# Head sums by accumulating float32 transposes, with more of the small subtractions and products on GpSimd

## The edit

The matmuls of `sum_heads` become accumulating float32 transposes. GpSimd takes the low halves of the second half of the projection weights (ScalarE writes their scaled float32 copy for it first), products 2 and 6 and difference 7 from VectorE, and the low halves of all four turned sums, for which ScalarE now always keeps a float32 copy. The bias of the rows moves to the head of GpSimd's list. Ten matmuls, `keep_warm`, are added on TensorE after the second sum. The feed-forward's second weight unit is loaded and prepared earlier, and the lists of all engines are put in a new order.

```diff
@@ block.sync
             for k in range(KT):
                 load_weights(k)
+            load_unit(1)
...
-            for u in range(1, ALL_UNITS):
+            for u in range(2, ALL_UNITS):
                 load_unit(u)
@@ block.gpsimd
+            def weights_low(k):
+                pool.wait_ge(wqkv_hi, KT + k + 1)
+                nc.gpsimd.tensor_tensor(wqkv[:, 1, 1, k, :], wraw[:, 1, k, :], wqkv[:, 1, 0, k, :],
+                                        ALU.subtract).then_inc(wqkv_lo_pool, 1)
             for k in range(KT):
                 x_low(k)
+            for k in range(KT):
+                weights_low(k)
             def difference(u):
-                pool.wait_ge(pool_angles_ready, 1)
+                pool.wait_ge(pool_angles_ready, POOL_DIFFERENCES.index(u) + 1)
+                ge(pool, dif_used, u - 3)
             def turned_low(rt):
-                pool.wait_ge(ot_kept, rt - TT // 2 + 1)
+                pool.wait_ge(ot_kept, rt + 1)
                 nc.gpsimd.tensor_tensor(ot[:, rt % 2, 1, :], ot32[:, rt % 2, :], ot[:, rt % 2, 0, :],
-                                        ALU.subtract).then_inc(ot_lo_pool, 1)
+                                        ALU.subtract).then_inc(ot_lo, 1)
@@ block.scalar
+            def second_weights_high(k):
+                act.wait_ge(wraw_loaded[1][k], 16)
+                nc.scalar.activation(wraw[:, 1, k, :], wraw[:, 1, k, :], ACT.Copy, scale=W_SCALE).then_inc(wraw_scaled, 1)
+                act.wait_ge(wraw_scaled, k + 1)
+                nc.scalar.activation(wqkv[:, 1, 0, k, :], wraw[:, 1, k, :], ACT.Copy).then_inc(wqkv_hi, 1)
             def turned(rt):
-                nc.scalar.activation(ot[:, rt % 2, 0, :], row_bank[rt], ACT.Copy, scale=O_SCALE).then_inc(ot_hi, 1)
-                if rt >= TT // 2:
-                    nc.scalar.activation(ot32[:, rt % 2, :], row_bank[rt], ACT.Copy, scale=O_SCALE).then_inc(ot_kept, 1)
+                nc.scalar.activation(ot[:, rt % 2, 0, :], row_bank[rt], ACT.Copy, scale=O_SCALE)
+                nc.scalar.activation(ot32[:, rt % 2, :], row_bank[rt], ACT.Copy, scale=O_SCALE).then_inc(ot_kept, 1)
@@ block.vector
                 else:
-                    own.tick(nc.vector.scalar_tensor_tensor(mine, turns, ROUND, mine, ALU.subtract, ALU.subtract))
+                    in_bank = UNITS - 1 - TT
+                    by_tile = [v.rearrange("p (t n) -> p t n", t=count) for v in (turns, mine)]
+                    own.tick(nc.vector.scalar_tensor_tensor(by_tile[1][:, :in_bank], by_tile[0][:, :in_bank], ROUND,
+                                                            by_tile[1][:, :in_bank], ALU.subtract, ALU.subtract))
+                    dve.wait_ge(dif_ready_pool, 1)
+                    nc.vector.scalar_tensor_tensor(pool_queries, by_tile[0][:, in_bank], ROUND, by_tile[1][:, in_bank],
+                                                   ALU.subtract, ALU.subtract).then_inc(pool_angles_ready, 1)
-            def turned_low(rt):
-                dve.wait_ge(ot_hi, rt + 1)
-                nc.vector.scalar_tensor_tensor(ot[:, rt % 2, 1, :], row_bank[rt], O_SCALE, ot[:, rt % 2, 0, :],
-                                               ALU.mult, ALU.subtract).then_inc(ot_lo, 1)
@@ block.tensor, sum_heads and after it
                             prod[half][:, quarter * KT + h, g, :, :].rearrange("p t d -> p (t d)"), ident,
-                            start=(g == 0), stop=(g == KV_HEADS - 1))
+                            start=(g == 0), stop=(g == KV_HEADS - 1), is_transpose=True)
+            def keep_warm(_):
+                pe.wait_ge(wo_hi, 1)
+                pe.wait_ge(dif_ready, differences_by_vector(UNITS))
+                for _ in range(WARM_UPS):
+                    nc.tensor.matmul(bank[4], wo_halves[:, 0, 0, 0:P], wo_halves[:, 0, 1, :], start=True, stop=True)
             def project_o(rt):
                 if rt == 0:
                     pe.wait_ge(wo_lo, 1)
-                if rt < TT // 2:
-                    pe.wait_ge(ot_lo, rt + 1)
-                else:
-                    pe.wait_ge(ot_kept, rt - TT // 2 + 1)
+                pe.wait_ge(ot_kept, rt + 1)
                 for a, h in HALVES:
-                    if a == 1 and rt >= TT // 2:
-                        pe.wait_ge(ot_lo_pool, rt - TT // 2 + 1)
+                    if a == 1:
+                        pe.wait_ge(ot_lo, rt + 1)
@@ the lists
-POOL_TILES = (0, 1)
-POOL_UNITS = tuple(u for u in range(UNITS) if u % TT in POOL_TILES)
+POOL_UNITS = (0, 1, 2, 4, 5)
-POOL_DIFFERENCES = (3,)
-POOL_ORDER = [("dif", 3), ("product", 0), ("product", 1), ("product", 4), ("product", 5), ("rows_bias", 0), ("rows_bias", 1),
-              ("rows_bias", 2), ("rows_bias", 3), ("wo_low", 0), ("product", 8), ("product", 9), ("product", 12), ("product", 13), ("turned_low", 2), ("turned_low", 3)]
+POOL_DIFFERENCES = (3, 7)
+POOL_ORDER = ([("rows_bias", rt) for rt in range(TT)] + [("dif", 3), ("product", 0), ("product", 1), ("product", 4), ("product", 5),
+              ("product", 2), ("product", 6), ("wo_low", 0), ("dif", 7), ("product", 8), ("turned_low", 0), ("product", 9),
+              ("turned_low", 1), ("product", 12), ("product", 13), ("turned_low", 2), ("turned_low", 3)])
...
-                [("whi", 0), ("sine", 0), ("sine", 1), ("sine", 2), ("rescore", 0), ("sine", 3), ("rescore", 1),
-                 ("square", 4), ("square", 5), ("narrow", 1), ("root", 1)] + [("wo_split", k) for k in range(KT)] + [("sine", 4),
-                 ("sine", 5), ("rescore", 4), ("turned", 0), ("sine", 6), ("rescore", 5), ("sine", 7),
-                 ("turned", 1), ("narrow", 2), ("table", ACT.Sqrt), ("spread", 0), ("spread", 1), ("deviation", 0),
-                 ("x1", 0), ("x1", 1), ("whi", 1), ("turned", 2), ("keep_high", 0), ("keep_high", 1), ("narrow", 3), ("whi", 2),
-                 ("narrow", 4), ("turned", 3), ("whi", 3), ("whi", 4), ("spread", 2)])
+                [("whi", 0), ("narrow", 1), ("sine", 0), ("sine", 1), ("sine", 2), ("rescore", 0), ("sine", 3), ("rescore", 1),
+                 ("square", 4), ("square", 5), ("root", 1), ("rescore", 2), ("whi", 1)] + [("wo_split", k) for k in range(KT)] +
+                [("sine", 4), ("sine", 5), ("rescore", 4), ("turned", 0), ("sine", 6), ("rescore", 5), ("sine", 7),
+                 ("turned", 1), ("narrow", 2), ("table", ACT.Sqrt), ("spread", 0), ("narrow", 3), ("whi", 2), ("spread", 1),
+                 ("deviation", 0), ("x1", 0), ("x1", 1), ("narrow", 4), ("turned", 2), ("turned", 3), ("keep_high", 0),
+                 ("keep_high", 1), ("whi", 3), ("whi", 4), ("spread", 2)])
...
-                [("rotate", k) for k in range(4)] + [("weights_low_1", k) for k in range(KT)] +
-                 ("scores", 0), ("scores", 1), ("value", 1), ("scores", 2), ("product", 2),
-                 ("rotate", 4), ("rotate", 5), ("scores", 3), ("product", 3),
-                 ("product", 6), ("product", 7), ("norm_inverse", 1),
-                 ("norm", 2), ("dif", 4), ("dif", 5), ("dif", 6), ("dif", 7), ("scores", 4), ("scores", 5),
-                 ("turned_low", 0), ("scores", 6), ("product", 10), ("scores", 7), ("turned_low", 1), ("product", 11), ("product", 14),
-                 ("product", 15), ("add", 0), ("add", 1), ("wlo", 0), ("ln", 0), ("dq", 1), ("dq", 2), ("wlo", 1), ("keep_low", 0),
-                 ("keep_low", 1), ("dq", 3), ("wlo", 2), ("dq", 4), ("add", 2), ("wlo", 3), ("add", 3), ("wlo", 4), ("ln", 1)])
+                [("rotate", k) for k in range(4)] +
+                [("dq", 1), ("norm_inverse", 0), ("norm", 0), ("dif", 0), ("dif", 1), ("norm", 1), ("dif", 2), ("value", 0),
+                 ("scores", 0), ("scores", 1), ("value", 1), ("scores", 2),
+                 ("rotate", 4), ("rotate", 5), ("scores", 3), ("product", 3), ("product", 7), ("norm_inverse", 1),
+                 ("norm", 2), ("dif", 4), ("dif", 5), ("dif", 6), ("scores", 4), ("scores", 5),
+                 ("scores", 6), ("product", 10), ("scores", 7), ("product", 11), ("product", 14),
+                 ("product", 15), ("wlo", 0), ("wlo", 1), ("add", 0), ("dq", 2), ("add", 1), ("ln", 0), ("dq", 3), ("wlo", 2),
+                 ("dq", 4), ("keep_low", 0), ("keep_low", 1), ("wlo", 3), ("add", 2), ("wlo", 4), ("add", 3), ("ln", 1)])
...
-                 ("directions", 4), ("turn_norms", 1), ("sum", 0), ("sum", 1), ("project_o", 0), ("project_o", 1),
-                 ("sum", 2), ("turn_x1", 0), ("turn_x1", 1), ("sum", 3), ("project_o", 2), ("project_o", 3)])
+                 ("directions", 4), ("turn_norms", 1), ("sum", 0), ("sum", 1), ("keep_warm", 0), ("project_o", 0), ("project_o", 1),
+                 ("sum", 2), ("sum", 3), ("turn_x1", 0), ("turn_x1", 1), ("project_o", 2), ("project_o", 3)])
```

More of the change, by code:

```diff
@@ L279, in build @@
         wqkv_hi, wqkv_lo = sem("wqkv_hi"), sem("wqkv_lo")
+        wraw_scaled, wqkv_lo_pool = sem("wraw_scaled"), sem("wqkv_lo_pool")
         prepared = sem("prepared")
@@ L292, in build @@
```

(41 more changed lines are left out.)

## The computation

```python
q, k, v = (x @ W.T + b)                  # 16, 8 and 8 heads of 32; q and k get the rotary turn
k, v = repeat(k, 2), repeat(v, 2)
phi(y) = concat(sin(p), cos(p)) / sqrt(32)   with p = (y / max(|y|, 1e-6)) @ rand_matrix.T   # 16 directions
kv  = einsum('bhsf,bhsd->bsfd', phi(k), v)   # summed over heads, token by token
out = einsum('bhsf,bsfd->bhsd', phi(q), kv)
out = out.reshape(b, s, 512) @ Wo.T + bo     # heads before tokens: rows of 512 mix 16 tokens of one head
x = layernorm(x + out)
gate, up = x @ Wg.T, x @ Wu.T            # Wg, Wu, Wd: 4-bit codes times a scale for each 32 inputs
x = layernorm(x + (gelu_tanh(gate) * up) @ Wd.T)
```

## Where the time went without the edit

| what | value |
|---|---|
| time, median of 2 runs | 376.99 us (375.2 to 378.78) |
| time of the profiled execution | 375.49 us |
| span of its slowest core (core 5) | 373.6 us |
| span of the core with the highest clock (core 2) | 345.0 us, mean granted clock 0.996 |
| mean granted clock of the cores 0, 1, 4, 5, 6, 7 | 0.911 to 0.917 |
| mean granted clock of the cores 2, 3 | 0.996, 0.993 |
| PE busy, core 5 | 363.6 us (97%) |
| DVE busy | 308.7 us (83%) |
| ACT busy | 191.6 us (51%) |
| POOL busy | 34.1 us (9%) |
| share of PE in the chain that ended last | 80% |

### Its profile

One profiled execution on the slowest core, in us unless ns is written; L12 is line 12 of the kernel. 1 busy time (PEld: TensorE's weight loads), 2 busy tenths in 40 slices (PEclk: granted clock), 3 DMA queues, 4 the chain that ended last, 5 costly groups with the idle time before them and its releaser, 6 DMA issues.

```text
span 373.6 us, 5266 instructions; the slowest of 8 cores (345.0 to 373.6 us)
## 1 busy us (share of the span) xinstructions
PE 363.6 (97%) x1890; PEld 203.3 (54%) x1890; DVE 308.7 (83%) x626; ACT 191.6 (51%) x306; POOL 34.1 (9%) x24
## 2 busy tenths in 40 slices
PE   7999999999999999999999999999999999999992
PEld 2368499699676444444444444444444444456770
DVE  1699897587579867969696999999999999998575
ACT  2676877354565533435253556535565554544345
POOL 1402985201100000000000000000000000000000
PEclk9999868888888888888889999999999999999998
DMA  7991100023013311313131332333322333330003
GB/s 187 282 313 64 32 0 2 0 81 117 2 28 114 113 56 58 112 56 114 58 112 56 114 112 79 97 108 112 114 78 101 107 120 108 109 84 3 0 2 112
DMA packets 17545, 32.86 MB, mean 88 GB/s; under 512 B 1904, under 2 KB 2288, under 8 KB 17392
## 3 DMA queue, kind: packets, MB, share of 16 engines
q1 hardware_dynamic: 16944, 31.48, 27.3%
q10 hardware_dynamic: 576, 1.05, 0.9%
HBM read 31.48 MB, written 1.05 MB: 87 GB/s over the span
## 4 chain that ended last, share of the span: by engine, by line
PE 80%; DVE 10%; issue 5%; DMA 2%; ACT 2%; SPq 0%; ACTq 0%
PE bank L1058 38%; PE bank L1068 18%; PE bank L1026 10%; PE bank L1043 3%; PE bank L1007 3%; DVE weights L856 3%; PE bank L947 2%; DMA zone_a<-xblk 2%; PE bank L979 2%; PE bank L967 1%; DVE zone_c L903 1%; PE bank L956 1%; DVE zone_d L873 1%; DVE zone_c L894 1%; DVE fp_bits L849 1%
## 5 line engine op out<-in xcount | busy, mean ns | idle before, releaser
L1058 PE MATMUL bank<-x_transposed,zone_a 128*128 128x512 f16 (+1 forms) x384 | 69.5, 340 | 0.6 <-DVE zone_c L907 0.6
L1058 PE MATMUL bank<-x_transposed,weights 128*128 128x512 f16 (+1 forms) x360 | 69.0, 353 | 0.0
L856 DVE SCALAR_TENSOR_TENSOR weights<-fp_bits,scale_ring 128x1024 f32<-128x1024 fp8e5 x48 | 58.4, 1216 | 0.2
L1058 PEld LDWEIGHTS bank<-x_transposed,zone_a 128*128 128x128 f16 x384 | 38.5, 101 | 31.0 <-issue 16.2
L1058 PEld LDWEIGHTS bank<-x_transposed,weights 128*128 128x128 f16 x360 | 37.1, 103 | 30.6 <-issue 4.9
L514 ACT ACTIVATE zone_c<-bank 128x512 f32<-128x512 f32 (+1 forms) x39 | 20.1, 515 | 64.8 <-PE bank L1058 64.7
L1058 PE MATMUL bank<-x_transposed,zone_b 128*128 128x512 f16 x192 | 46.3, 402 | 0.0
L873 DVE TENSOR_TENSOR zone_d<-zone_c,zone_d 128x512 f16<-128x512 f32 (+1 forms) x39 | 23.1, 593 | 23.9 <-ACT zone_d L560 23.9
L560 ACT ACTIVATE zone_d<-zone_c 128x512 f16<-128x512 f32 (+1 forms) x39 | 21.4, 550 | 33.1 <-DVE zone_c L907 33.1
L1068 PE MATMUL bank<-weights,zone_d 128*128 128x512 f16 x144 | 35.9, 398 | 0.0
L1068 PE MATMUL bank<-zone_a,zone_d 128*128 128x512 f16 x144 | 35.8, 398 | 0.0
(11 more groups left out here) (115 smaller groups left out, 481.7 us busy)
## 6 DMA issues: line engine op xcount, KB each, us to landing
code_ring<-codes SPq DMA_DIRECT2D x48, 256.0 KB, 2.9
scale_ring<-scales SPq DMA_DIRECT2D x48, 256.0 KB, 2.7
zone_a<-wqkv ACTq DMA_DIRECT2D x4, 256.0 KB, 9.4
zone_a<-xblk SPq DMA_DIRECT2D x4, 256.0 KB, 8.9
zone_a<-wqkv SPq DMA_DIRECT2D x4, 256.0 KB, 9.5
rows<-x_rows SPq DMA_DIRECT2D x1, 1024.0 KB, 16.5
wo_rows<-wo SPq DMA_DIRECT2D x1, 1024.0 KB, 18.4
out<-rows SPq DMA_DIRECT2D x4, 256.0 KB, 2.1
```

The costliest lines, as they stand in the source:

```text
L856: nc.vector.scalar_tensor_tensor(by_nibble(two(W32, u, UW)), by_nibble(two(BITS, u, UW).bitcast(F8)), FP4_BITS * FFN_SCALE, two(SCL, u, UC ...
L1058: last = nc.tensor.matmul(ps[:, lo:hi], hidden_weight(c, m, kt, a, nt), xt[:, h, kt, lo:hi], start=(kt == 0 and a + h == 0), stop=(kt == K ...
```

## A guess before measuring

TensorE was taken to bound the slowest core almost everywhere, at a clock of about 0.8 in the changed stretch. A 10.5 us advance, worth 8.5 us at 0.81, gave 377.0 - 8.5 = 368.5 us, range 357 to 375.

## Measured

The kernel now needs 3.6% less time.

| | before | after |
|---|---|---|
| median of all executions | 377.48 us (10, 375.2 to 378.92) | 372.59 us (12, 362.84 to 389.82) |
| profiled execution, its time and slowest core | 375.49, core 5: 373.6 us | 362.84, core 3: 361.0 us |
| granted clock of the eight cores there | two at 0.99, six at 0.91 | 0.952 to 0.979 |
| ratio after to before | | 0.9643, 95% interval 0.9583 to 0.9703 |

Cores come in pairs (0 and 1, 2 and 3, ...), a pair can be held at a granted clock of 0.81 for some 160 us, one such pair sets the time of the whole run, and the ratio compares executions of before, which at 375 us and more all fit the held level, with executions of after in which no pair was held. A core of the kernel before that stays free takes 345 to 351 us.

The account below looks back on a forecast made before the run.

Parts of the forecast that it names:

- The sums: TensorE's head sums in attention: 128 products at 0.29 us each, about 36.1 us, should shrink to about 16.8, saving 19.3 us.
- The ten added matmuls: On TensorE, ten matmuls of 512 columns at 0.27 us each give back 2.7 us, leaving a ceiling of about 16.6 us.
- The 10.5 us by which the feed-forward stage was to move up: Stage start: ScalarE's waits of 3.72 and 5.54 us plus smaller moves off VectorE, less ScalarE's second copy, give 10.5 us.
- The worth of an advance at 0.81: Work moved up is done at clock 0.81, so 10.5 us of feed-forward advance is worth 8.5 us.
- The return to full clock in its place: In the feed-forward stage the clock, 0.81 at 180 to 190 us, is full from 200 us on, assumed unmoved.
- The side remark that less work in the sums might leave the clock higher: Less TensorE work in the head sums could keep the clock higher for a while, giving a few us more.
- The way to no gain that was named: GpSimd's products ahead of low halves and the output weights' split make TensorE wait: about 378 us; within 2% had chance 0.36.
- The level of 377 us: Whole kernel before the change: 377.0 us, the base from which the 8.5 us gain was subtracted.

## Review

### Why the prediction was right in its time and wrong in its way there

**The main cause.** The measured 0.9643 is a difference in granted clock, not in work. The kernel before ran with pairs of cores held at 0.81 for some 160 us (its held core took 373.6 us, its free one 345.0 us in the same execution), and the changed kernel's executions in the ratio, three of thirteen, had all cores free (354.1 to 361.0 us in the one that was profiled). A free core of the change is slower than a free core of before: where no core is held, the kernel before takes 349.2 to 353.2 us (measured in a later set), and the change took 362.0 to 365.1 us, by the medians 3.5% more. Side by side on one chip where both had held cores, the change took 0.985 of the time before (0.9762 to 0.994); there its median held core took 369.9 us against 373.2 us, and its median free core 355.6 us against 347.4 us.

**The sums: right.** The prediction took the 128 products from 0.29 to 0.13 us each on a held core, from 36.1 to 16.8 us in all. Two blocks of 64 took 8.63 and 8.58 us on a held core, 17.2 us together; at full clock a block took 7.15 us, half of the 14.56 us before.

**The ten added matmuls: right in size, but they cost nothing.** They were counted as 2.7 us given back. They took 2.80 us on a held core and 2.32 us at full clock, and the projection behind them still had to wait 0.24 and 0.19 us for the second turned sum, so they filled time in which TensorE would have waited.

**The 10.5 us by which the feed-forward stage was to move up: the step that failed.** It was read from ScalarE's waits for the sums, 3.72 and 5.54 us, as if only TensorE's work in that stretch were new. The held cores of the change start the stage at 95.9 to 98.5 us against 96.2 to 98.4 us before, no advance, and a free core at 98.2 us against 86.5 us. What took it is the part of the change that the prediction passed over: the second weight unit's decoding stands ahead of VectorE's angles. On a free core VectorE waits 5.78 us for its codes and then works 4 us longer on it, since its uint16 operations take 1.04 to 1.31 us instead of 0.22 us while GpSimd adds the row biases. All behind it is late: TensorE idles 8.51 us, its granted clock falls to 0.50, and the next 32 matmuls take 7.09 us instead of 3.79 us. On a held core the delay is the same, though the pause is not: TensorE came to the second sum of squares at 53.1 us on one held core, without a pause but after a stretch at 0.50, and at 51.7 us on the other of its pair, at 0.81 and after a wait of 4.87 us; the held cores of before came to it at 41.3 to 42.3 us. With the decoding put back behind the attention products, two cores held over nearly the same stretch as the kernel before (39 to 198 us) began the stage at 89.2 and 90.8 us, where its held cores began it at 96.2 to 98.4 us: the advance was back, though it was at most 9.2 us. With every core free the same kernel took 353.1 us in place of 362.8. With the row biases alone moved away from the decoding it took 357.7 us in the one execution with every core free; by the median free core this is worth 2 us (353.7 against 355.6 us).

**The worth of an advance at 0.81: right as a mechanism on held cores, but nothing came of it where every core was free.** The forecast gave 8.5 us for 10.5 us. The two cores with the decoding put back took 367.0 and 367.7 us, against 371.8 to 373.6 us of the held cores of before. The kernel before with nothing but the transposes, on two cores held from 36 to 199 us, began the stage at 84.7 and 85.8 us and took 364.4 and 365.2 us: an advance of 10 to 14 us was worth 7 to 9 us. With all cores free the same kernel took 351.0 us where the one before takes about 350, as TensorE only waited elsewhere, 4.97 us for a turned sum's low half and 4.53 us for the norm's rows. So the transposes gain where TensorE is held and give nothing where it is free.

**The return to full clock in its place: wrong.** On a held core of the change the hold began at about 17 us instead of 35 and ended at about 177 us instead of 198. That shift, 20 us more of the feed-forward stage at full clock or 20 times 0.19 = 3.8 us, covers the 2.7 us which such a core gains; the work does not. Why the hold begins when it does is open.

**The side remark that less work in the sums might leave the clock higher: it did not bear out.** With the transposes alone 28 of 32 pairs were held, where the kernel before beside it had 25 of 44. A pause does not do it either: with one wait added to the kernel before, which lets TensorE idle some 8 us near 41 us, 14 of 24 pairs were held; the hold of the kernel before sets in near 35 us, before the pause near 41 us begins. The change itself was held in 15 of 24 pairs while the kernel before beside it was held in 42 of 44, so something in it does seem to lower the odds, but which part is open: with the early decoding put back it was 19 of 32, on another chip, where the change itself did not run. How often the same kernel is held went from 6 of 52 to 42 of 44 between two sets on one chip, so part of the 0.9643 belongs to the set and not to the kernel, and the runs cannot say how much.

**The way to no gain that was named** put GpSimd in TensorE's way through its products. GpSimd did get in the way, but in VectorE's, and at a time when it had seemed idle. The level of 377 us was right as a base only for held cores. So the measured time (about 364 us by the ratio, 372.6 us by the median of all executions) lies in the predicted range of 357 to 375 us by luck, through two errors that work against each other: no advance was made, and executions without a held core were not reckoned with.

On the clock, the Trainium skill (TensorE: Matmul & The Clock Gate, section "Seeing it yourself") tells of a limiter that takes a whole die to 13/16 of the clock once three of its cores run dense matmuls, and holds it while the load lasts. The level agrees (0.81). The rest differs here, and the measurement decides: cores 2 and 3 stayed at 0.99 beside cores 0 and 1 at 0.91, and held cores came back to 1.00 at times between 178 and 251 us with TensorE busy all the time. On GpSimd and VectorE the Trainium skill says (SBUF — State Buffer, section "SBUF: two separate sides") that the two share a port pair under an exclusive lock held for the whole instruction, where VectorE's operation runs in a two-port mode or has two inputs in SBUF. If the decoding operations are of that kind, a 0.22 us one should last until a 1.23 us one of GpSimd ends, and the trace agrees: 1.04 to 1.31 us each.

### What to carry to other kernels

Before a shorter stage is counted as gained, follow the other engines' lists through it with every new entry priced where it stands; a small job ahead of the first link of a long chain (here a decoding with a wait) can cost as much as a halved bulk job saves: the first link came 10 us later, and the halved sums saved up to 9 us on held cores and nothing at full clock. When a core's mean granted clock differs from its neighbour's by 0.08, compare cores at equal clock first, slowed down over the same stretch, and only then the kernels. VectorE's uint16 decoding, which took 0.22 us an operation alone and up to 1.31 us beside GpSimd, belongs where GpSimd is idle.

### What the runs showed of the hardware

- Cores are held in pairs at a granted clock of 0.81, for about 160 us in every trace, wherever the hold begins: from 35 to 198 us in the kernel before, from 17 to 177 us in the changed one, and with the transposes alone from 36 to 199 us on one pair and from about 84 to 245 us on two other pairs of the same execution. It ends with TensorE fully busy. A hold costs the kernel before 27 us (median held core 373.9 us, median free core 346.7 us, in one set of runs) and the changed one 14 us (369.9 against 355.6 us); part of the latter's hold falls into waits, as TensorE's 8.51 us pause of a free core was 0 to 4.87 us on held ones.
- Transposes bring the clock back up: with only float32 transposes on TensorE from 61 us on, it rose from 0.50 to 1.00 by 67 us, as it did with plain float32 matmuls in the same place.
- After the same pause and in front of the same matmuls, the clock came back at different times on different cores of one execution: in the changed kernel it stayed at 0.50 until about 65 us on three cores, though TensorE was busy without a break from 50 us on, and was back at 1.00 by 56 us on the other five. That is worth about 5 us of a core's span.
